# A quarter of the turned pixels made by TensorE instead of loaded, in a two-layer spectral convolution

### What is the reference?

```python
def _L0(X):                       # 64 -> 64 channels
    res = X @ W_res + b_res       # the residual, pixel by pixel
    X_ft = rfft2(X)               # 32 x 16 modes kept, each mixed over channels
    top = einsum('bixy,ioxy->boxy', X_ft[:, :, :16, :16], w0)
    bot = einsum('bixy,ioxy->boxy', X_ft[:, :, -16:, :16], w1)
    return silu(irfft2(top and bot) + res)

def _L1(X):                       # 32 x 17 modes kept, mixed; no residual, no silu
    return irfft2(mix(rfft2(X)))

x = x + _L0(_gn(x))
x = x + _L1(_gn(x))
```

### What does the change do?

In chunks 3 and 7 of each half, `pixels0` no longer loads `xt`: TensorE transposes the pixels of `x` into a PSUM bank `pt`, one step ahead of their use, VectorE copies the bank to SBUF (`xo`, two slots), and the residual matmuls read it there. The slots of `xt` go round the remaining chunks. The PSUM bank for `pt` comes from the mode sums, which now use two of the four banks of the inverse: the column sums in the first half stand 5 steps apart instead of 6, the mode sums run in steps 22 to 29 instead of 16 to 19 and 24 to 27, with waits on either side. Some tables move to a shorter-lived part of SBUF.

```diff
+    FOURTH = 4
...
-        sx = t.ps("sx", [P, 512])
+        xo = t.sb("xo", [P, 2, BANK])
+        pt = t.ps("pt", [P, BANK])
...
+        ROOM = PER - PER // FOURTH
...
-        APART, START = 6, (0, 7)
+        SPACING = ((0, 5), (7, 6))
...
-        MODES_AT = {16 + 8 * n + i: (n, i) for n in range(2) for i in range(4)}
-        KEEP_AT = {20: 0, 28: 1}
+        MODES_AT = {22 + 4 * n + i: (n, i) for n in range(2) for i in range(4)}
+        KEEP_AT = {26: 0, 30: 1}
+        sx = [G.ps[:, n] for n in range(2)]
...
+        def by_tensor(s):
+            return s % FOURTH == FOURTH - 1
+        def place(n):
+            return BLK * (n - n // FOURTH)
+        def turn_count(b, half, i):
+            return SB * (PER // FOURTH * b + UNIT // FOURTH * half + i // SB // FOURTH) + i % SB
...
-                    v, m = divmod(BLK * (PER * b + n) + a + TSLOTS, BLK * PER)
-                    if v < B:
+                    v, m = divmod(BLK * ROOM * b + place(n) + a + TSLOTS, BLK * ROOM)
+                    if v < B and not by_tensor(n):
                         sp.wait_ge(pixels, J * (BLK * (PER * b + n) + a + 1))
-                        xt_load(v, m // BLK, m % BLK)
+                        xt_load(v, m)
...
+                def turn(b, half, i):
+                    n, (a, j) = UNIT * half + i // SB, divmod(i % SB, J)
+                    if i % SB == 0:
+                        pe.wait_ge(loaded[n % SLOTS], 16 * (PER // SLOTS) * b + 16 * (n // SLOTS) + 16)
+                    count = turn_count(b, half, i)
+                    if not is_first(count):
+                        pe.wait_ge(turned_copied, count)
+                    for c in range(4):
+                        tr = nc.tensor.transpose(pt[:, c * P:(c + 1) * P], x[:, n % SLOTS, j, a * BANK + c * P:a * BANK + (c + 1) * P], k["ident"][:])
+                    tr.then_inc(turned, 1)
...
+                        if i + 1 < STEPS and by_tensor((i + 1) // SB):
+                            turn(b, half, i + 1)
                         if not (isinstance(step, int) and step < 2):
                             pe.wait_ge(silu, step - 1)
                         G.last(z[:, i % 2], half, s, a, j)
+                        if by_tensor(s):
+                            pe.wait_ge(turned_copied, turn_count(b, half, i) + 1)
                         for c in range(4):
-                            mm = nc.tensor.matmul(z[:, i % 2, c * P:(c + 1) * P], xt[:, m % TSLOTS, j, c * P:(c + 1) * P], k["wscaled"][:, b],
+                            mm = nc.tensor.matmul(z[:, i % 2, c * P:(c + 1) * P], here[:, c * P:(c + 1) * P], k["wscaled"][:, b],
                                                   start=False, stop=True, skip_group_check=True)
...
                         if i in MODES_AT and half == 0 and not first:
+                            if i == min(MODES_AT):
+                                G.complete(pe, b, 1)
                             mode(b - 1, *MODES_AT[i])
+                        if i == STEPS - 1 and half == 0 and not first:
+                            pe.wait_ge(kept, 2 * b)
...
                     for i in range(STEPS):
+                        if by_tensor(i // SB):
+                            dve.wait_ge(turned, turn_count(b, half, i) + 1)
+                            dve.wait_ge(pixels, SB * PER * b + STEPS * half + i - 1)
+                            nc.vector.tensor_copy(xo[:, i % 2], pt[:]).then_inc(turned_copied, 1)
                         if i in low_at[half] and not last:
                             G.low(dve, *low_at[half][i], after, 1 - half)
```

More of the change, by code:

```diff
@@ L747, in pixels0 @@
         xt_loaded = t.sems("xt_loaded", TSLOTS)
-        names = ("pixels", "silu", "added", "summed", "t_copied", "squared", "reduced", "folded", "final", "u_loaded", "modes", "kept")
-        pixels, silu, added, summed, t_copied, squared, reduced, folded, final, u_loaded, modes, kept = (t.sem(n) for n in names)
+        names = ("pixels", "silu", "added", "summed", "t_copied", "squared", "reduced", "folded", "final", "u_loaded", "modes", "kept",
+                 "turned", "turned_copied")
+        (pixels, silu, added, summed, t_copied, squared, reduced, folded, final, u_loaded, modes, kept,
+         turned, turned_copied) = (t.sem(n) for n in names)
+        ROOM = PER - PER // FOURTH
         tab = k["cols_w1"][:].rearrange("p (a t m) -> p a t m", a=HALF, t=3)
         NS = KN // 2 * L1.KYR
-        APART, START = 6, (0, 7)
+        SPACING = ((0, 5), (7, 6))
         sums_at, high_at, low_at = [], [], []
-        for first in START:
+        for first, APART in SPACING:
             sums_at.append({first + APART * r: r for r in range(lay.RR)})
@@ L782, in load, with xt_load @@
                     sp.dma_start(x[:, n % SLOTS], x_dram[b, n]).then_inc(loaded[n % SLOTS], 16)
-                def xt_load(b, n, a):
-                    m = BLK * n + a
-                    sp.dma_start(xt[:, m % TSLOTS], xt_dram[b, n, :, a]).then_inc(xt_loaded[m % TSLOTS], 16)
+                def xt_load(b, m):
+                    n = m // BLK + m // BLK // (FOURTH - 1)
+                    sp.dma_start(xt[:, m % TSLOTS], xt_dram[b, n, :, m % BLK]).then_inc(xt_loaded[m % TSLOTS], 16)
                 def xt_next(b, n, a):
-                    v, m = divmod(BLK * (PER * b + n) + a + TSLOTS, BLK * PER)
-                    if v < B:
+                    v, m = divmod(BLK * ROOM * b + place(n) + a + TSLOTS, BLK * ROOM)
+                    if v < B and not by_tensor(n):
                         sp.wait_ge(pixels, J * (BLK * (PER * b + n) + a + 1))
-                        xt_load(v, m // BLK, m % BLK)
+                        xt_load(v, m)
                 def x1_store(b, n):
@@ L835, in _ @@
                 for m in range(TSLOTS):
-                    xt_load(0, m // BLK, m % BLK)
+                    xt_load(0, m)
                     if m % BLK:
@@ L863, in mode @@
                         pe.wait_ge(u_loaded, 32 * (v + 1))
-                        if not (is_first(v) and n == 0):
-                            pe.wait_ge(kept, 2 * v + n)
                     xis = range(KN // 2 * n + 2 * i, KN // 2 * n + 2 * i + 2)
-                    mm = modes_of(nc, sx[:, 2 * i * L1.KYR:], u, tab, L1, xis, i == 0, i == 3)
+                    mm = modes_of(nc, sx[n][:, 2 * i * L1.KYR:], u, tab, L1, xis, i == 0, i == 3)
                     if i == 3:
@@ L876, in body @@
                         step = SB * PER * b + STEPS * half + i
-                        if j == 0:
-                            m = BLK * (UNIT * half + s) + a
-                            pe.wait_ge(xt_loaded[m % TSLOTS], 16 * (BLK * PER // TSLOTS) * b + 16 * (m // TSLOTS) + 16)
+                        if by_tensor(s):
+                            here = xo[:, i % 2]
+                        else:
+                            m = place(UNIT * half + s) + a
+                            here = xt[:, m % TSLOTS, j]
+                            if j == 0:
+                                pe.wait_ge(xt_loaded[m % TSLOTS], 16 * (BLK * ROOM // TSLOTS) * b + 16 * (m // TSLOTS) + 16)
+                        if i + 1 < STEPS and by_tensor((i + 1) // SB):
+                            turn(b, half, i + 1)
                         if not (isinstance(step, int) and step < 2):
@@ L897, in _ @@
                         forward(B - 1, 1, c)
+                pe.wait_ge(kept, 2 * (B - 1))
                 for n, i in MODES_AT.values():
@@ L995, in keep @@
                     dve.wait_ge(modes, 2 * v + n + 1)
-                    nc.vector.tensor_copy(spectrum[:, v, n * NS:(n + 1) * NS], sx[:, 0:NS]).then_inc(kept, 1)
+                    nc.vector.tensor_copy(spectrum[:, v, n * NS:(n + 1) * NS], sx[n][:, 0:NS]).then_inc(kept, 1)
                 def body(b, half, after, new):
@@ L1213, in build @@
              "signs": t.sb("signs", [KG, 2]), "pairs": t.sb("pairs", [C, P]), "ones": t.sb("ones", [P, 8]),
-             "wdiag": t.sb("wdiag", [P, P]), "wres": t.sb("wres", [C, C]), "bias": t.sb("bias", [2 * B, C]),
-             "wscaled": t.sb("wscaled", [P, B, P])}
+             "wscaled": t.sb("wscaled", [P, B, P]), "cols_w1": t.sb("cols_w1", [P, 2 * 3 * L1.KYR])}
         for n, lay in enumerate((L0, L1)):
-            k[f"cols_w{n}"] = t.sb(f"cols_w{n}", [P, 2 * 3 * lay.KYR])
             k[f"inv_w{n}"] = t.sb(f"inv_w{n}", [P, W])
         with Tiles(nc, "w0") as tw:
+            k |= {"wdiag": tw.sb("wdiag", [P, P]), "wres": tw.sb("wres", [C, C]), "bias": tw.sb("bias", [2 * B, C]),
+                  "cols_w0": tw.sb("cols_w0", [P, 2 * 3 * L0.KYR])}
             spectrum, sq = tw.sb("spectrum", [P, B, L0.S]), tw.sb("sq", [P, B, C])
```

### What does the profiler show before the change?

The page is one execution under the profiler, slowest core; times in us unless marked ns, Lnnn a source line. Parts: engine busy times, 40 slices in busy tenths (PEclk is TensorE's granted clock), DMA queues, the critical chain, the costliest instruction groups (busy, mean ns, idle before and its releaser), DMA issues. The chain is left out here.

```text
span 2652.7 us, 55515 instructions
## 1 busy us (share of the span) xinstructions
PE 2185.3 (82%) x22630; PEld 1436.0 (54%) x22630; DVE 1445.8 (55%) x1213; ACT 1132.7 (43%) x1697; POOL 899.9 (34%) x388
## 2 busy tenths in 40 slices
PE   6999997368989989998898889975399778877977
PEld 1665566256666767767676666754244323432432
DVE  5887784245646656565565647553245345334434
ACT  6787682155646556564564646551111100100110
POOL 5786681025544445454454545450000000000000
PEclk8999997579999999999999999986555555555555
DMA  9998895368989989898998989985688988988987
GB/s 398 347 360 309 302 359 235 76 224 338 391 307 378 374 315 398 341 372 317 373 392 294 396 341 383 396 335 202 239 342 377 388 332 338 424 331 335 402 355 334
DMA packets 186199, 892.00 MB, mean 336 GB/s; under 512 B 34222, under 2 KB 57552, under 8 KB 101360
## 3 DMA queue, kind: packets, MB, share of 16 engines
q1 hardware_dynamic: 177312, 886.13, 85.3%
q10 hardware_dynamic: 8656, 2.57, 0.4%
HBM read 598.41 MB, written 290.20 MB: 335 GB/s over the span
## 5 line engine op out<-in xcount | busy, mean ns | idle before, releaser
L951 POOL TENSOR_TENSOR b_x<-b_x,b_sl 128x1024 f32<-128x1024 f32 x256 | 603.0, 2367 | 764.1 <-DMA b_x<-in_x 415.7
L970 DVE TENSOR_REDUCE b_part<-b_q 128x64 f32<-128x1024 f32 x256 | 498.7, 1959 | 147.1 <-ACT b_q L911 142.7
L884 PEld LDWEIGHTS b_z<-k_wscaled,b_xt 128*128 128x128 f32 x4096 | 563.2, 199 | 23.0
L884 PE MATMUL b_z<-k_wscaled,b_xt 128*128 (+1 forms) x4096 | 564.4, 283 | 0.0
L1180 DVE TENSOR_TENSOR x_x<-x_x,p_z 128x1024 f32<-128x1024 f32 x256 | 312.6, 1221 | 427.5 <-PE p_z L1104 427.5
L934 ACT ACTIVATE b_sl<-b_z 128x512 f32<-128x512 f32 x512 | 303.2, 595 | 436.9 <-PE b_z L884 376.4
L1104 PE MATMUL p_z<-p_g,k_inv_h 33*128 33x512 f32 x1024 | 460.8, 1079 | 1.2 <-ACT p_g L1085 1.2
L680 DVE SCALAR_TENSOR_TENSOR b_g<-b_g,k_signs,b_pg 34x512 fp32r<-34x512 f32 x256 | 188.8, 750 | 346.4 <-ACT b_g L675 343.4
L1085 ACT ACTIVATE p_g<-p_pg 128x512 f32<-128x512 f32 x128 | 76.0, 597 | 628.0 <-PE p_pg L1077 544.5
L703 PE MATMUL b_z<-b_g,k_inv_h 98*128 98x512 f32 x512 | 257.6, 503 | 98.8 <-ACT b_sl L934 78.1
L333 POOL TENSOR_TENSOR a_red<-a_red,a_q 128x1024 f32<-128x1024 f32 x120 | 288.4, 2404 | 46.0 <-ACT a_q L295 36.9
(11 more groups left out here) (72 smaller groups left out, 1343.4 us busy)
## 6 DMA issues: line engine op xcount, KB each, us to landing
w_arena<-in_x SPq DMA_DIRECT2D x128, 1024.0 KB, 6.0
b_xt<-in_xt SPq DMA_DIRECT2D x256, 512.0 KB, 12.1
b_x<-in_x SPq DMA_DIRECT2D x128, 1024.0 KB, 12.0
x<-b_x SPq DMA_DIRECT2D x128, 1024.0 KB, 13.9
x_x<-x SPq DMA_DIRECT2D x128, 1024.0 KB, 22.0
out<-x_x SPq DMA_DIRECT2D x128, 1024.0 KB, 24.1
m_w<-in_w SPq DMA_DIRECT2D x17, 1024.0 KB, 6.4
t<-b_ts SPq DMA_DIRECT2D x256, 66.0 KB
```

Of the source, the lines that this page charges most:

```text
L884: mm = nc.tensor.matmul(z[:, i % 2, c * P:(c + 1) * P], xt[:, m % TSLOTS, j, c * P:(c + 1) * P], k["wscaled"][:, b], start=False, stop=Tru ...
L951: nc.gpsimd.tensor_tensor(here, here, sl[:, J * a:J * (a + 1)], ALU.add).then_inc(added, 1)
L970: nc.vector.tensor_reduce(part[:, BLK * (s % SUB) + a], q[:, a].rearrange("p j (w c) -> p c (j w)", c=C), AX.X, ALU.add).then_inc(reduced, 1)
```

### How long did it take before?

| what | value |
|---|---|
| profiled execution, its own time | 2654.47 us |
| its span | 2652.7 us |
| TensorE busy, whole span | 2185.3 us (82%) |
| VectorE, ScalarE, GpSimd busy | 55%, 43%, 34% |
| 1300 to 1500 us: TensorE busy, granted clock | 177.82 us, 0.95 |
| 1300 to 1500 us: DMA share, rate | 0.94, 366 GB/s |
| 2200 to 2652 us (third pass): DMA share, granted clock | 0.87, 0.50 |
| 760 to 1700 us: column sums and mode sums, TensorE | 78.0 us and 73.6 us |
| GpSimd idle before its add until the pixels had landed, whole span | 415.7 us |

### Faster or slower?

New time over old: 1.040, so slower.

The changed kernel took 2756.87 us (median of 4, 2752.1 to 2760.48) against 2649.87 us (4 runs, 2645.67 to 2652.56): 107 us slower, ratio 1.040, 95% interval 1.038 to 1.043.

The account below looks back on a forecast made before the run. Transfers were taken to bound the second pass at 9.7 us a chunk; up to 0.7 us of relief, with transposes and partly hidden copies added, left 9.35 us, so 0.35 x 128 = 45 us less: 2605 us, range 2560 to 2680.

Parts of the forecast that it names:

- the relief: Second pass: a quarter of the turned loads gone, 25 of 334 MB, worth 0.7 us a chunk, 93 us at most.
- Transfers set the pace, so 7.5% fewer bytes are worth up to 93 us.: Second pass: transfers bound each chunk at 9.7 us; 7.5% fewer bytes bring 0.7 us a chunk over 128 chunks.
- The transposes cost 0.18 us each, 0.7 us a chunk.: TensorE, second pass: 16 transposes in each fourth chunk add 2.9 us there, bringing TensorE to 8.8 us a chunk.
- VectorE's copies cost some 2 us a turned chunk, part of it hidden.: Second pass: four copies queue behind VectorE's other work; TensorE loses 2 us a turned chunk, 0.5 us a chunk, partly hidden.
- The way to the other side: late pixels and VectorE together lose 4 us a turned chunk, 2690 us.: Second pass: late pixels and VectorE cost 32 turned chunks 4 us each beyond relief; near 2690 us; slower given 0.30.
- The first and third passes keep their work.: Outside the second pass: the first and third passes' work was claimed unchanged; no size given.

### Why was the prediction wrong?

The forecast was 2605 us, 45 us faster; the time was 2757 us, 107 us slower. The main cause: in three of the four turned chunks of an image TensorE waits, for 2.0 to 3.1 us, until VectorE has copied its transposes out of the only PSUM bank that holds them, and the copy stands in VectorE's order behind reductions of 1.95 us. With the copies left out the kernel took 2655 us, 102 us less; with the copies kept but placed one step earlier, 2678 us; with only the reductions ahead of them cut short, 2675 us. About 80 of the 102 us are thus the place in the order. The other 20 or so (2678 against 2655 us) stay even with the copy a step earlier; the runs do not divide them further, and a second PSUM bank was not tried. Moving the four copies to ScalarE, where they stand behind the silu of the step before, took 2868 us.

The Trainium skill's page "PSUM — Partial Sum Buffer" (section "Engine vs sequencer instructions") says that the queues of ScalarE, VectorE and GpSimd are strictly first in, first out. The trace agrees: a copy whose input was ready at 1254.66 us ran at 1258.09 us, as the reduction before it ended.

Step by step through the runs, as medians, the loss adds up: the new schedule of the sums alone +6 us (2653.0 to 2658.7), a quarter of the turned loads gone -15 (to 2643.9), the transposes +11 (to 2655.3), the copies and the waits for them +102 (to 2756.9). The forecast had the relief at about -90 us, the copies at about +45 and the other two at nothing. So of the 152 us between forecast and time some 75 are relief that did not come, 57 the copies, and 17 the transposes and the schedule; the last 3 us lie between the times of the kernel before beside these runs and in the result.

- "Transfers set the pace, so 7.5% fewer bytes are worth up to 93 us." This step failed. With the loads gone and neither transposes nor copies in their place the kernel gained 15 us against the same schedule with all loads. The DMA share of 0.93 was a mean over places with different limits. The first nine chunks of an image took 89.9 us with all loads and 90.3 us without a quarter of the turned ones, while the share there fell from 0.91 to 0.85: transfers did not set the pace. The last seven went from 64.2 to 61.0 us at a share of 0.96 and 0.95, and TensorE waited nine times in 800 us, 36 us in all, for pixels to land, with the DMA engines at a share of 0.94 to 1.09 in each wait: there they did.
- "The transposes cost 0.18 us each, 0.7 us a chunk." The mechanism was right, the size too large: at full clock a step grew by 0.42 us, 1.7 us a turned chunk or 0.4 us a chunk, and without them the kernel fell by only 11 us, a third of a microsecond a turned chunk. Most of their time fits into gaps that TensorE has anyway: with them it was busy for 5.8 us more an image, and idle for 3.6 us less.
- "VectorE's copies cost some 2 us a turned chunk, part of it hidden." The order behind reductions and behind work that waits for ScalarE was named rightly, and TensorE's bare wait was 2.2 us a turned chunk, as a mean. The overlap failed: little of it was hidden, and lost clock came on top. Against the kernel without the copies, TensorE was idle for 1.8 us more a turned chunk, and busy for 1.0 us more with the same number of matmuls, at a granted clock of 0.94 instead of 0.96; behind a wait of 3.05 us, residual matmuls took 1.75 us instead of 1.06. By the medians it is 102 / 32 = 3.2 us a turned chunk, against the 1.4 us (0.35 us a chunk) that the forecast left for it. The wait lies in the loop from TensorE to VectorE and back: the transposes stand ahead of the step's other matmuls in TensorE's order, so all of these wait too.
- "The way to the other side: late pixels and VectorE together lose 4 us a turned chunk, 2690 us." That was the right side and nearly the right mechanism, with the shares wrong: TensorE's waits for late pixels were 15 us in 800 us against 41 us for the copies. It fell short by 67 us: 4 us in 32 turned chunks are 128 us, of which it let the transfers give back all but 40, where they gave back 15.
- "The first and third passes keep their work." This held: up to the second pass's first add 568 us both times, behind the start of its last 876 us before and 874 us after.

### What carries over to other kernels?

When work is given to an engine because it has idle time, ask what stands ahead of it in that engine's order at the moment it is needed: VectorE was busy 56% of the time, ScalarE 41%, and both made TensorE wait. A round trip through one buffer (transposes out, copy, transposes again) should be placed so that the copy is the next thing its engine does: here that gave back 79 of 107 us. A second buffer is the other way to try; no run here did. And a high mean share of DMA time is not yet a limit everywhere: the run that takes the transfers away and puts nothing in their place tells what they are worth before anything is built to replace them.

### What did the runs show of the hardware that was not expected?

A wait cost TensorE more than its length here: after 3.05 us of standing still the granted clock fell from 1.00 to 0.50, residual matmuls took 1.75 us instead of 1.06 and four transposes 1.06 us instead of 0.60 for a while. The kernel before shows the same: behind 3.48 us of standing still, the residual matmuls at 1250.76 us took 1.91 us at a clock of 0.50. Over 900 to 1700 us the granted clock was 0.94 before and in the changed kernel, 0.96 with the copies left out, 0.97 with the copies a step earlier and 0.89 with ScalarE copying, the kernel that waits most.

Four transposes of 128x128 in f32 take one matmul instruction each and 0.60 us together, while the four residual matmuls of the same size take two each and 1.06 us; between other matmuls the four transposes lengthen a step by 0.42 us.
